# Causal linear attention: denominators from running sums of the key features instead of extra value columns

### What does this kernel compute?

```python
def _feature_map(x):
    return jax.nn.elu(x) + 1.0

def step(carry, qkv_t):              # q_t, k_t have gone through the feature map
    S, z = carry
    S = S + jnp.einsum('bhd,bhe->bhde', k_t, v_t)
    z = z + k_t
    num = jnp.einsum('bhd,bhde->bhe', q_t, S)
    den = jnp.einsum('bhd,bhd->bh', q_t, z) + eps
    return ((S, z), num / den[..., None])
```

### What was edited?

The four extra columns a head go away, in the value tile, the state and its update. VectorE runs a scan along the 128 tokens of every pair of heads over the transposed key features (eight scans a chunk, two after each mask of the scores), which starts from the last column of the chunk before. GpSimd copies that last column aside and multiplies the running sums by the query features in place. TensorE sums the products over the features with a selector of ones, eight products a chunk. The "den" unit moves from behind the numerators of its chunk to the chunk's start.

```diff
--- before.py
+++ after.py
@@ -38,7 +38,6 @@
 H0, D0 = 16, 8
 H2, D2 = 16, 64
 STRIP = E + D0
-VW = D2 + 4
 PAIRS = H2 // 2
 EXPERTS = (32, 16)
 INNER = 64
@@ -204,8 +203,8 @@
     order = []
     for c in range(NC):
         a, b, d = (nexts[3 * c + k:3 * c + k + 1] for k in range(3))
-        order += parts("num", c, 0) + parts("sc", c + 1, 0, 1) + parts("num", c, 1) + a
-        order += parts("num", c, 2) + parts("sc", c + 1, 2, 3) + parts("num", c, 3) + parts("den", c) + b
+        order += parts("den", c) + parts("num", c, 0) + parts("sc", c + 1, 0, 1) + parts("num", c, 1) + a
+        order += parts("num", c, 2) + parts("sc", c + 1, 2, 3) + parts("num", c, 3) + b
         order += parts("U", c, 0) + parts("kv", c + 2, 0) + parts("U", c, 1) + parts("kv", c + 2, 1) + d
         order += parts("kv", c + 2, 2, 3) + parts("kT", c + 2)
     return order
@@ -229,8 +228,8 @@
     ("wo3", ("kv", 2, 3)), ("r", ("kT", 2, 0)), ("sq", ("kT", 2, 1)), ("var", ("num", 1, 1)), ("ve", ("num", 1, 1)),
     ("pow", ("num", 1, 1)), ("bc", ("num", 1, 3)), ("xo", ("num", 1, 3)),
     ("logit", ("kv", 3, 0)), ("sig", ("kv", 3, 1)), (0, ("kT", 3, 0)), (1, ("num", 2, 0)), (2, ("num", 2, 1)),
-    (3, ("num", 2, 2)), (4, ("num", 2, 3)), (5, ("den", 2, 0)), (6, ("U", 2, 0)), (7, ("U", 2, 1)),
-    (8, ("num", 3, 1)), ("cwT", ("num", 3, 3)), ("cw", ("den", 3, 0)),
+    (3, ("num", 2, 2)), (4, ("num", 2, 3)), (5, ("U", 2, 0)), (6, ("U", 2, 1)), (7, ("den", 3, 0)),
+    (8, ("num", 3, 1)), ("cwT", ("num", 3, 3)), ("cw", ("U", 3, 0)),
 )
 
 
@@ -493,7 +492,7 @@
         relu2 = fs
         exp2 = ft
         k2 = cst[:, C_MASK0:C_LAMQ].rearrange("p (b t) -> p b t", b=2)
-        v2_flat = sb("v2", [P, 2 * H2 * VW])
+        v2_flat = sb("v2", [P, 2 * H2 * D2])
         v2 = v2_flat[:, :].rearrange("p (b h w) -> p b h w", b=2, h=H2)
 
 
@@ -503,7 +502,11 @@
             "p b h (q w) -> p b h q w", w=32)[:, :, :, :, 0:D0]
         kT2_half = sb("kT2_half", [P, GROUP])
         kT2 = [t.rearrange("p (r t) -> p r t", r=PAIRS // 2) for t in (arena[:, 11648:12160], kT2_half[:, :])]
-        S2 = sb("S2", [P, PAIRS, VW])
+        S2 = sb("S2", [P, PAIRS, D2])
+        Z2 = [arena[:, 3072 + CH * p:3072 + CH * (p + 1)] for p in range(3)] \
+            + [arena[:, 12160:12288], S0[:, :], upd[:, :], w0[:, 4, :], w0[:, 5, :]]
+        carry = sb("carry", [P, PAIRS])
+        den_sel, one = sb("den_sel", [P, 6]), sb("one", [P, 1])
         den2 = sb("den2", [P, CH])
         rden = sb("rden", [P, 2, CH])
 
@@ -598,6 +601,7 @@
         d_den = [sem(f"c_denominator_rows_stored{b}") for b in range(2)]
         d_rb = [sem(f"c_denominator_rows_spread{b}") for b in range(2)]
         c_den = sem("c_denominator_step")
+        c_scan, c_carry, c_qz = sem("c_running_sum_ready"), sem("c_carry_ready"), sem("c_query_sum_products_ready")
         c_empty = {"er": c_er, "v": c_v, "kT": c_kT, "mask": c_mask, "den": c_den, "add": c_add}
 
         a_y, c_y_out = sem("a_output_ready"), sem("c_output_ready")
@@ -905,7 +909,7 @@
                     for i in range(2):
                         for h in range(2):
                             rows = slice(64 * h, 64 * h + 64)
-                            pe.matmul(bank[4 + h][64 * i:64 * i + 64, o_], S2[rows, 2 * m + i, 0:D2],
+                            pe.matmul(bank[4 + h][64 * i:64 * i + 64, o_], S2[rows, 2 * m + i, :],
                                       q2[mine][2 * m + i][rows, t0], start=True, stop=False)
                     if m == 0:
                         pe.wait_ge(c_v, g * 8 + (2 * c + 2))
@@ -914,26 +918,22 @@
                     for h in range(2):
                         for i in range(2):
                             head = 2 * (2 * m + i) + h
-                            last = pe.matmul(bank[4 + h][64 * i:64 * i + 64, o_], v2[:, c % 2, head, 0:D2],
+                            last = pe.matmul(bank[4 + h][64 * i:64 * i + 64, o_], v2[:, c % 2, head, :],
                                              probs[:, c % 2, head, :], start=False, stop=True)
                     if m == 3:
                         last.then_inc(c_num, 1)
                 elif step == "den":
+                    pe.wait_ge(c_qz, PAIRS * (n + 1))
                     for i in range(2):
                         for q in range(4):
-                            pe.matmul(b[32 * q:32 * q + 4, 0:CH], S2[:, 2 * q + i, D2:VW], q2[mine][2 * q + i][:, t0],
-                                      start=(i == 0), stop=False)
-                        for h in range(2):
-                            for q in range(4):
-                                head = 2 * (2 * q + i) + h
-                                last = pe.matmul(b[32 * q:32 * q + 4, 0:CH], v2[:, c % 2, head, D2:VW],
-                                                 probs[:, c % 2, head, :], start=False, stop=(i == 1 and h == 1))
+                            last = pe.matmul(b[32 * q:32 * q + 4, 0:CH], den_sel[:, 2 - 2 * i:6 - 2 * i], Z2[2 * q + i],
+                                             start=(i == 0), stop=(i == 1))
                     last.then_inc(c_filled, 1)
                 elif step == "U":
                     for t in range(4):
                         for h in range(2):
                             head = 2 * (4 * m + t) + h
-                            last = pe.matmul(b[64 * h:64 * h + 64, t * VW:(t + 1) * VW],
+                            last = pe.matmul(b[64 * h:64 * h + 64, t * D2:(t + 1) * D2],
                                              k2[:, c % 2, head * D2:(head + 1) * D2], v2[:, c % 2, head, :],
                                              start=True, stop=True)
                     last.then_inc(c_filled, 1)
@@ -948,7 +948,7 @@
                         pe.wait_ge(f_t[0], NG * (NPAIR[0] + 1))
                     elif g == 0 and kind == "loop" and unit == ("num", 0, 0):
                         pe.wait_ge(d_w2, 112)
-                        pe.wait_ge(init_s2, 7)
+                        pe.wait_ge(init_s2, 5)
                         pe.wait_ge(f_h[0], NG * NPAIR[0])
                     hook(u)
                     if kind != "first" and unit == ("q", 0, 0):
@@ -1181,9 +1181,10 @@
                     act.activation(exp2[:, k % 2, :], b[:, :], ACT.Exp).then_inc(c_er, 1)
                 elif step == "kv":
                     h0 = 8 * (m - 2)
-                    act.activation(v2[:, c % 2, h0:h0 + 8, 0:D2], b[:, :].rearrange("p (h d) -> p h d", d=D2),
+                    act.activation(v2[:, c % 2, h0:h0 + 8, :], b[:, :].rearrange("p (h d) -> p h d", d=D2),
                                    ACT.Copy).then_inc(c_v, 1)
                 else:
+                    wait(act, c_scan, PAIRS * (n - 1) + 4 * (m + 1))
                     act.activation(kT2[m], b[:, :].rearrange("p (q t) -> p q t", q=4),
                                    ACT.Copy).then_inc(c_kT, 1)
 
@@ -1424,6 +1425,13 @@
                     heads = probs[:, c % 2, 8 * (m // 2):8 * (m // 2) + 8, :].rearrange("p (q h) t -> p q h t", h=2)
                     dve.tensor_tensor(heads[:, :, m % 2, :], b[:, :].rearrange("p (h t) -> p h t", h=4),
                                       tri[:, None, :].to_broadcast([P, 4, CH]), ALU.mult).then_inc(c_mask, 1)
+                    if n == 0 and m == 0:
+                        dve.wait_ge(init_s2, 4)
+                    for p in (2 * m, 2 * m + 1):
+                        first = n % (2 * NC) == 0
+                        wait(dve, c_carry, PAIRS * (n - 1) + p + 1)
+                        dve.tensor_tensor_scan(Z2[p], one[:, :].to_broadcast([P, CH]), kT2[p // 4][:, p % 4, :],
+                                               0.0 if first else carry[:, p:p + 1], ALU.mult, ALU.add).then_inc(c_scan, 1)
                 elif step == "den":
                     dve.tensor_scalar(den2[:, :], b[:, 0:CH], 1e-6, None, ALU.add).then_inc(c_den, 1)
                     wait(dve, d_den[c % 2], 16 * (g * 2 + c // 2))
@@ -1435,7 +1443,7 @@
 
                         dve.memset(own, 0.0).then_inc(c_add, 1)
                     else:
-                        dve.tensor_tensor(own, own, b[:, 0:4 * VW].rearrange("p (q w) -> p q w", q=4),
+                        dve.tensor_tensor(own, own, b[:, 0:4 * D2].rearrange("p (q w) -> p q w", q=4),
                                           ALU.add).then_inc(c_add, 1)
 
             def main2(g, par, hook):
@@ -1672,11 +1680,10 @@
 
                 pool.wait_ge(a_attn, NG * NC)
                 pool.memset(sg[1][:, :, :, :], 0.0).then_inc(init_s2, 1)
-                pool.memset(v2[:, :, :, D2:VW], 0.0).then_inc(init_s2, 1)
-                pool.wait_ge(init_s2, 2)
-                for k in range(4):
-                    pool.memset(v2[:, :, :, :].rearrange("p b (q k) w -> p b q k w", k=4)[:, :, :, k, D2 + k],
-                                1.0).then_inc(init_s2, 1)
+                pool.memset(den_sel[:, :], 0.0).then_inc(init_s2, 1)
+                pool.memset(one[:, :], 1.0).then_inc(init_s2, 1)
```

(16 more changed lines are left out.)

### Where does the old version spend its time?

One profiled execution on the slowest core, in us unless ns is written; L12 is line 12 of the kernel. 1 busy time (PEld: TensorE's weight loads), 2 busy tenths in 40 slices (PEclk: granted clock), 3 DMA queues, 4 the chain that ended last, 5 costly groups with the idle time before them and its releaser, 6 DMA issues.

```text
span 1406.9 us, 28336 instructions
## 1 busy us (share of the span) xinstructions
PE 1313.0 (93%) x11314; PEld 945.9 (67%) x11314; DVE 861.0 (61%) x2073; ACT 628.7 (45%) x1140; POOL 382.7 (27%) x350
## 2 busy tenths in 40 slices
PE   6988898789999999999999999999999996899997
PEld 4656666567777777767766666666666674577775
DVE  4677777687655655555447575747475747555553
ACT  4433334254554555465435353535353433344443
POOL 1111211165565555640000000000000000356564
PEclk9999999899999999999999999999999998999999
DMA  7000000100000000000211010111020111000000
GB/s 254 2 1 1 1 2 1 46 1 2 0 1 0 1 0 1 1 1 25 74 43 47 23 48 23 44 27 45 25 46 25 39 36 46 1 8 16 8 16 15
DMA packets 27802, 35.05 MB, mean 25 GB/s; under 512 B 4016, under 2 KB 25528, under 8 KB 26936
## 3 DMA queue, kind: packets, MB, share of 16 engines
q1 hardware_dynamic: 27672, 33.25, 8.4%
HBM read 29.05 MB, written 4.19 MB: 24 GB/s over the span
## 4 chain that ended last, share of the span: by engine, by line
PE 73%; DVE 13%; issue 7%; ACT 3%; POOL 3%; DMA 1%; DVEq 0%; POOLq 0%; SPq 0%; ACTq 0%
PE bank L715 12%; PE bank L717 11%; PE bank L716 11%; PE bank L917 4%; PE bank L1015 4%; PE bank L764 4%; PE bank L895 4%; PE bank L908 3%; PE bank L975 3%; PE bank L848 3%; PE bank L936 2%; PE bank L969 2%; PE bank L881 2%; PE bank L929 2%; DVE top L1507 1%
## 5 line engine op out<-in xcount | busy, mean ns | idle before, releaser
L1387 DVE TENSOR_TENSOR ft<-fs,bank 128x512 f32<-128x512 f32 x192 | 132.1, 688 | 185.2 <-PE bank L717 183.3
L1155 ACT ACTIVATE fs<-bank 128x512 f32<-128x512 f32 x208 | 124.4, 598 | 265.9 <-PE bank L717 265.9
L1618 POOL TENSOR_TENSOR h_lo<-y_or_h,h_hi 128x512 fp32r<-128x512 f32 x144 | 185.6, 1291 | 195.6 <-ACT h_hi L1077 195.2
L717 PE MATMUL bank<-x_hi_r,w_lo 128*128 128x512 f32 x480 | 189.9, 396 | 0.0
L1180 ACT ACTIVATE fs<-bank 128x512 f32<-128x512 f32 x128 | 76.7, 599 | 174.8 <-PE bank L717 174.7
L1425 DVE TENSOR_TENSOR probs<-bank,cst 128x512 f32<-128x512 f32 x128 | 82.2, 685 | 70.7 <-PE bank L895 70.4
L1300 DVE TENSOR_TENSOR probs<-bank,cst 128x512 f32<-128x512 f32 x128 | 85.1, 687 | 63.9 <-PE bank L764 62.7
L1612 POOL TENSOR_TENSOR x_lo<-XT,x_hi_r 128x512 fp32r<-128x512 f32 x24 | 30.8, 1285 | 339.2 <-ACT x_hi_r L1067 339.2
L717 PEld LDWEIGHTS bank<-x_hi_r,w_lo 128*128 128x128 f32 x480 | 90.5, 189 | 21.5
L1618 POOL TENSOR_TENSOR h_lo<-probs,h_hi 128x512 fp32r<-128x512 f32 x64 | 82.9, 1295 | 76.9 <-ACT h_hi L1077 76.8
L715 PE MATMUL bank<-x_hi_r,w_hi 128*128 128x512 f32 x208 | 92.3, 444 | 3.6 <-DVE probs L1387 2.6
(11 more groups left out here) (233 smaller groups left out, 2969.8 us busy)
## 6 DMA issues: line engine op xcount, KB each, us to landing
arena<-den_rows SPq DMA_DIRECT2D x32, 256.0 KB, 5.3
w_ffn<-den_rows SPq DMA_DIRECT2D x32, 256.0 KB, 5.5
w_ffn<-in_w SPq DMA_DIRECT2D x1, 3264.0 KB, 20.9
den_rows<-rden SPq DMA_DIRECT2D x32, 64.0 KB, 1.5
out<-XT SPq DMA_DIRECT2D x8, 256.0 KB, 2.1
XT<-in_x SPq DMA_DIRECT2D x1, 1792.0 KB, 9.0
w_ffn<-in_w SPq DMA_DIRECT2D x1, 1728.0 KB, 12.9
arena<-in_w SPq DMA_DIRECT2D x1, 1536.0 KB, 6.6
```

The costliest lines, as they stand in the source:

```text
L717: return pe.matmul(out_, w_rest, x, start=False, stop=stop)
L1155: act.activation(fs[:, s % 2, :], bank[s % 2][:, :], ACT.Silu).then_inc(f_s[i], 1)
L1387: dve.tensor_tensor(dst, fs[:, s % 2, :], bank[2 + s % 2][:, :], ALU.mult).then_inc(f_t[i], 1)
L1618: pool.tensor_tensor(h_lo[:, s % 3, :], fh[s % 3], h_hi[:, s % 3, :].bitcast(F32), ALU.subtract).then_inc(f_hl[i], 1)
```

### What were the times without the change?

| | us |
|---|---|
| median of 3 runs | 1411.58 |
| lowest, highest | 1407.26, 1411.66 |
| the profiled execution | 1408.64 |
| its span in the trace | 1406.9 |
| TensorE busy in the span | 1313.0 (93%) |
| VectorE busy | 861.0 (61%) |
| ScalarE busy | 628.7 (45%) |
| GpSimd busy | 382.7 (27%) |

### What was expected?

TensorE was taken to bound the attention stage. Group terms of 4 - 4 + 4 gave about +4 us, less perhaps 1 us of slack per routing chunk: near nothing, 1410 us, range 1395 to 1427.

### What happened to the run time?

Slower: a run takes 3.4% more time than it did.

The changed kernel takes 1457.55 us (median of 4 runs, 1455.51 to 1458.65), the kernel before 1411.62 us beside it (1407.26 to 1414.94). The ratio is 1.0339, with a 95% interval of 1.0315 to 1.0363: 46 us slower. Its traced span is 1456.4 us.

A forecast was written before the change was run, and what follows sets the result against it.

The forecast's parts named there:

- TensorE's gain: Denominator step in each of 32 chunks: 0.9 us less on TensorE, about 29 us, perhaps 1 us more from narrower updates.
- The price of a scan: Eight 128x128 scans a chunk on VectorE: 0.3 to 0.5 us each, some 3.4 us a chunk at 0.42.
- Where the scans hurt: Routing chunk, VectorE busy 13.9 of 15 us: 3.4 us almost whole onto TensorE; room in three of four chunks.
- the sum: Whole kernel: 4 - 4 + 4, about +4 us, from seven groups with routing, the first group and the last.
- allowance for slack: Routing chunks: slack not visible in the trace, perhaps 1 us each, taken off the sum to reach near nothing.
- GpSimd's products have room everywhere: All chunks: GpSimd, busy 2.6 us of a steady 70 us stretch, was said to have room for the products.
- The strongest way to the slower side: Every chunk: scans take 0.55 us, masks and feature maps queue behind pairs of them; about 1428 us. No separate chance given.

### Why the prediction missed

The forecast was 1410 us in a range of 1395 to 1427; the kernel took 1457.55 us, against 1411.62 before. The main cause of the measured outcome is VectorE's time in the chunks where it is already full (now busy 14.4 of 15 us in the routing chunk): 256 scans, which GpSimd's products make longer still. With the scans and the products both left out the kernel took 1377.1 us, with the scans alone 1415.5, with the products alone 1387.8, and with both it takes 1457.6. So the scans cost 38.4 us, the products 10.8 us (each with the one-column copies on GpSimd), and the two together 80.5 us.

**TensorE's gain: right.** The prediction took 29 us from the shorter denominator step and perhaps 1 from narrower updates. Measured with everything else left out: 33 us (1410.0 to 1377.1). In the trace the step went from 1.42 to 0.55 us.

**The price of a scan: a little low.** It was put at 0.42 us, from 0.29 us for an element-wise operation of that shape, in a range of 0.3 to 0.5 us. Without products beside it, a scan that starts from a carried column takes 0.467 us, one that starts from zero 0.406 us. The Trainium skill, "DVE: opcode table, instruction layouts, handler registers and perf-mode slots", section "Datapath and trigger behaviour", says that the built-in scan runs at half throughput. This trace agrees that it is slower, but by a factor of 1.4 and not of 2: 0.406 us against the 0.29 us of the element-wise operation over the same 128 columns. No run varies the length, so how much of either is a fixed cost stays open.

**Where the scans hurt: right.** The prediction had them fall on the routing chunk, at about 3.4 us there, with room in the others, and came to about the time of the kernel before. It put a group with routing at 0.6 us over the 70.5 us of before; with scans alone these groups took 71.1 to 72.2 us, but for the seventh with 74.4. Against the kernel with neither, the routing chunk grew from 14.4 to 17.4 us with scans alone, the next one by 1.0 us, the two others by 0.2 us at most. The kernel with scans alone took 1415.5 us, 5.5 us over the kernel before, where the sum had 4 us before its allowance for slack.

**"GpSimd's products have room everywhere": this step failed.** The prediction looked at GpSimd's share, 2.6 of 70 us, and priced the products at nothing, for GpSimd's own queue and for VectorE beside it. They add 42.1 us to the kernel with scans alone, in two ways that the runs tell apart.

First, a scan beside a product is longer. All 256 scans took 135 us with the products and 110 us without; one form went from 468 to 640 ns on average. Three quarters of the element-wise operations that were put in the scans' place took 0.41 or 0.53 us on average, the others 0.31, where 0.29 us had been the price. With one-column copies in place of the products, which hold GpSimd longer (212.7 us in all against 138.7), the scans were back at 0.467 us. With the products alone, an old 128x512 operation of VectorE with two operands in on-chip memory went from 688 to 815 ns. The masks, which read one operand from PSUM, stayed at 674 to 685 ns in all these kernels. The Trainium skill, "SBUF — State Buffer", section "Who interferes with whom", says that a VectorE instruction with two SBUF inputs contends with a GpSimd instruction that reads SBUF, and that one with at most one SBUF input, outside the two-port modes, does not. The trace agrees with it in the scans (468 to 640 ns) and in the masks. The one-column copies read on-chip memory too, and beside them the scans showed no stretching (0.467 us). By the section "Terms" of that page the loser is blocked for the whole instruction; here no scan took over 0.760 us, 0.28 us more than the 0.476 us of its form alone, where a product takes 0.46 us or more, so no scan shows a wait for a whole product.

Second, GpSimd works through its queue in order in these traces, and a small operation of each group, the power that turns the normalisation's variance into a factor, stands behind the copies and products of a chunk. TensorE waited 14.8 us for it in all, against 1.7 us before. Moving it ahead won only 5.0 us (1452.6), since TensorE then waited 10.3 us for the next VectorE operation of the normalisation. Only with both taken away, copies for products and the power ahead, does most of the 42.1 us go, 35.4 us: 1422.1 us. From there, real products cost 30.5 us and the old place of the power 27.6 us (1449.7), while both cost 35.4 us together: either one alone is enough to make the chunk late. The 27.6 us are with the copies, which hold GpSimd longer than the products, so for the products' own queue I take this as an upper estimate; no run measures it without the stretching.

A smaller part lies at the two ends of the stage. The new denominator step stands at the start of its chunk and waits for scan, copy and product: 5.29 us in the first chunk and 8.05 us in the last, 13.3 us in all. With scans alone the same two waits come to 9.3 us, with neither to 2.3 us (and 4.0 us at the numerators right behind). No run takes this wait away by itself.

**The strongest way to the slower side**, scans of 0.55 us that queue ahead of masks and feature maps, was put at 1428 us. It named the right direction and the right mean (the 256 scans beside the products took 0.56 us on average), but by luck: it blamed the scan itself, which takes 0.467 us alone, spread the cost over every chunk, where one in four shows none (21.2 us in both kernels), and had no term for GpSimd's queue. At the price per scan that it had put, the kernel took about 30 us more.

A part of the loss is TensorE's clock, for which the prediction had no term. The mean granted clock over the span fell from 0.980 in the kernel before to 0.953. In the routing chunk it was 0.73, between the 2.4 and the 1.2 GHz level, over 5 us in which TensorE came out of 2.94 us without work, and a 128x512 product of the projections went from 487 to 537 ns on average. The kernel with neither scans nor products has the same 10,290 matmul records as the changed one, and TensorE is busy 1285.2 us in it at a clock of 0.979, against 1314.2 us at 0.953. So, as an estimate, up to 29 of the 80.5 us are matmuls that take longer and overlap less, and the rest is waiting. With copies and the power ahead it is busy 1295.5 us at 0.970, with products in their place 1313.2 us at 0.953: 17.7 of those 30.5 us. No run separates this term from the waits beside which it appears.

### What carries over to other kernels?

An engine with a low busy share is not free: look at what else stands in its queue at that place, and at which of its operations run beside those of the busy engine while both read on-chip memory. Price new work in the stretch where the receiving engine is fullest (here the routing chunk, one in four, grew by 3.0 us for 3.7 us of scans), and keep a second engine's new work out of that same stretch. When new work goes to two engines, measure each part alone and both together; here 38 and 11 us became 80.

### What did the runs show of the hardware that was not expected?

- A scan of 128x128 in f32 takes 0.406 us when it starts from a constant and 0.467 us when it starts from a column in memory.
- VectorE operations with two operands in on-chip memory were stretched beside GpSimd's 128x128 products (scans from 0.47 to at most 0.760 us, a 128x512 operation from 688 to 815 ns on average), but not beside one-column copies that kept GpSimd busy for longer (212.7 against 138.7 us).
- GpSimd's products are stretched as well: 0.46 us is the mean of the shortest form, and a pair of them took 1.76 us at 888.16 us beside three VectorE operations. The profile's durations on GpSimd are rough.
- The same 10,290 matmul records kept TensorE busy for 1285.2 us at a mean granted clock of 0.979 and for 1314.2 us at 0.953.
